# A four-layer gated cross-attention block: adapters projected in plain float32, and two reorderings around the second attention

**Trace summary.** One profiled execution on the slowest core, in us unless ns is written; L12 is line 12 of the kernel. 1 busy time (PEld: TensorE's weight loads), 2 busy tenths in 40 slices (PEclk: granted clock), 3 DMA queues, 4 the chain that ended last, 5 costly groups with the idle time before them and its releaser, 6 DMA issues.

```text
span 580.1 us, 7054 instructions
## 1 busy us (share of the span) xinstructions
PE 427.4 (74%) x2676; PEld 338.2 (58%) x2676; DVE 374.7 (65%) x698; ACT 210.8 (36%) x321; POOL 166.4 (29%) x178
## 2 busy tenths in 40 slices
PE   3647767965899987998999999977489982001276
PEld 2446756433555545866989989866368872000165
DVE  4376776447478894524544545467846668999965
ACT  3212211222577654324454444424245534111021
POOL 1040100039656520022122221102422205855300
PEclk9678986555599998977999999997779995555557
DMA  7500001001212110010111111010000000000002
GB/s 259 169 0 2 0 1 73 1 0 36 75 39 75 57 57 0 19 37 22 51 47 46 55 36 37 1 49 35 28 27 28 1 0 0 0 1 1 0 2 72
DMA packets 11992, 20.88 MB, mean 36 GB/s; under 512 B 1866, under 2 KB 6198, under 8 KB 11830
## 3 DMA queue, kind: packets, MB, share of 16 engines
q1 hardware_dynamic: 11958, 20.43, 10.7%
HBM read 19.31 MB, written 1.05 MB: 35 GB/s over the span
## 4 chain that ended last, share of the span: by engine, by line
PE 58%; DVE 25%; ACT 4%; POOL 4%; issue 4%; DMA 2%; SPq 1%; DVEq 0%; ACTq 0%; POOLq 0%
PE banks L1018 11%; PE banks L1019 11%; PE banks L1020 11%; PE banks L986 3%; PE banks L122 3%; PE banks L124 2%; PE banks L123 2%; DVE xn_all L182 2%; PE banks L702 2%; DVE stats L171 2%; PE banks L217 2%; DVE xt_lo L231 2%; DVE arena_f L835 2%; PE banks L704 2%; POOL rstd L195 2%
## 5 line engine op out<-in xcount | busy, mean ns | idle before, releaser
L1018 PE MATMUL banks<-arena_r 128*128 128x256 f32 x248 | 70.5, 284 | 1.4 <-DVE arena_f L1193 1.4
L1019 PE MATMUL banks<-arena_r 128*128 128x256 f32 x248 | 70.3, 283 | 0.0
L1020 PE MATMUL banks<-arena_r 128*128 128x256 f32 x248 | 70.2, 283 | 0.0
L1018 PE MATMUL banks<-xt_hi,arena_r 128*128 128x512 f32 x148 | 63.6, 430 | 8.2 <-DVE xt_lo L231 6.0
L1100 POOL TENSOR_TENSOR arena_r<-arena_f,arena_r 128x512 fp32r<-128x512 f32 x25 | 33.4, 1336 | 120.5 <-ACT arena_r L1116 120.5
L1182 DVE TENSOR_TENSOR arena_r<-arena_f,arena_r 128x1024 fp32r<-128x1024 f32 x25 | 35.1, 1404 | 50.5 <-ACT arena_r L1140 50.5
L1019 PE MATMUL banks<-xt_lo,arena_r 128*128 128x512 f32 x148 | 62.6, 423 | 0.0
L1020 PE MATMUL banks<-xt_hi,arena_r 128*128 128x512 f32 x148 | 61.7, 417 | 0.0
L193 POOL TENSOR_SCALAR veps<-mv 128x4 f32<-128x4 f32 (+2 forms) x17 | 3.9, 231 | 177.7 <-DVE mv L174 177.6
L835 DVE TENSOR_REDUCE arena_f<-banks 128x4 f32<-128x1024 f32 x32 | 38.6, 1216 | 17.4 <-PE banks L945 17.2
L1220 DVE TENSOR_TENSOR arena_f<-arena_f 128x1024 f32<-128x1024 f32 x22 | 27.0, 1225 | 35.4 <-ACT arena_f L1132 35.2
(11 more groups left out here) (242 smaller groups left out, 1008.0 us busy)
## 6 DMA issues: line engine op xcount, KB each, us to landing
arena_f<-in_l1f_w SPq DMA_DIRECT2D x25, 256.0 KB, 2.6
arena_f<-in_l1a_k SPq DMA_DIRECT2D x8, 512.0 KB, 3.6
arena_f<-in_l2f_w SPq DMA_DIRECT2D x6, 384.0 KB, 3.0
CT<-in_ctx_t SPq DMA_DIRECT2D x1, 1024.0 KB, 4.9
X<-in_x SPq DMA_DIRECT2D x2, 512.0 KB, 8.5
CN<-in_ctx SPq DMA_DIRECT2D x1, 1024.0 KB, 13.0
out_x<-X SPq DMA_DIRECT2D x2, 512.0 KB, 2.9
arena_f<-in_l0a_w SPq DMA_DIRECT2D x1, 768.0 KB, 8.3
```

The source lines that it names most:

```text
L1018: pe.matmul(out, ll, rh, start=start, stop=False, skip_group_check=True)
L1019: pe.matmul(out, lh, rl, start=False, stop=False, skip_group_check=True)
L1020: return pe.matmul(out, lh, rh, start=False, stop=stop, skip_group_check=True)
```

**Starting point.**

| what | value |
|---|---|
| time, median of 3 runs | 579.79 us (578.63 to 580.35) |
| the profiled execution's own time | 582.21 us |
| span of the profile | 580.1 us |
| TensorE clock granted, mean over the span | 0.809 of full speed |
| TensorE matmul busy | 427.4 us (74%) |
| VectorE busy | 374.7 us (65%) |
| ScalarE busy | 210.8 us (36%) |
| GpSimd busy | 166.4 us (29%) |
| chain that ended last, by engine | PE 58%, DVE 25%, ACT 4%, POOL 4%, issue 4%, DMA 2% |

**Task.**

```python
x = x + tanh(g_xattn[0]) * L0_xattn(layernorm(x), ctx, ...)
x = x + tanh(g_ffn[0])   * L0_ffn(layernorm(x), ...)          # adapters
x = x + tanh(g_xattn[1]) * L1_xattn(layernorm(x), ctx, ctx, gamma)
x = x + tanh(g_ffn[1])   * L1_ffn(layernorm(x), ...)          # experts
...
x = x + tanh(g_ffn[3])   * L3_ffn(layernorm(x), ...)          # adapters

def L0_ffn(x, Wr, br, Wd, bd, Wu, bu):        # 8 experts of rank 16, the best 2 are kept
    w = top-2 of softmax(x @ Wr + br + bonus), renormalized
    h = relu(einsum('btd,edr->betr', x, Wd) + bd)
    return einsum('bte,betd->btd', w, einsum('betr,erd->betd', h, Wu) + bu)

def L3_ffn(x, router_w, down, up):
    w = softmax over the top 2 of x @ router_w.T
    return x + einsum('bser,bse,erd->bsd', einsum('bsd,edr->bser', x, down), w, up)

def L1_xattn(q, k, v, gamma):                 # 8 heads of 16 over the 128 rows of x; 256 columns are the positions
    sm = softmax(einsum('bhdq,bhdl->bhql', q, k) / 4)
    return gamma * einsum('bhql,bhdl->bhdq', sm, v)
```

**Modification.** In both adapter stages the turned rows are kept in float32: ScalarE copies the whole group from its banks with one operation, and each tile and half is multiplied by the float32 weights in one matmul. The high and low parts, of the rows and of the weights, are gone. In the second layer's attention the last scores of odd steps (29 and 31) go to another pair of banks, so that their writing waits for the exponentials of two steps before. The three tiles of the second norm piece of the experts' head are scaled ahead of the last batch's reciprocal and addition, not behind it. The banks into which the experts' two groups are turned change places, and the arena's offsets grow.

```diff
@@ -102,12 +102,12 @@
 
 
 CONST_COLS = 2 * P + 20
-L1A_ARENA = 6200
-L1F_WEIGHTS = 17400
+L1A_ARENA = 8000
+L1F_WEIGHTS = 18400
 L1F_PARTS = 9216
 L2F_ARENA = 9400
 L2F_WEIGHTS = 15600
-ARENA_F = 19000
+ARENA_F = 20000
 ARENA_R = 13312
 
 
@@ -523,11 +523,9 @@
     s = lambda x: m.sem(f"{name}_{x}")
     gate = m.tg[:, 4:5] if first else m.tg[:, 7:8]
     norm = Norm(m, stage)
-    xt = Transposed(m, [[m.bank[4], m.bank[5]], [m.bank[6], m.bank[7]]], norm,
-                    lambda g, c: m.xt_hi[:, c, G * g:G * g + G, :], lambda g, c: m.xt_lo[:, c, G * g:G * g + G, :])
+    xt = m.work([P, KC, NB, P])
+    xt_banks = [m.banks2[2], m.banks2[3]]
     W = m.sb(f"{name}_w", [P, KC, ER + E])
-    W_hi = m.sb(f"{name}_w_hi", [P, KC, ER + E], F32R)
-    W_lo = m.sb(f"{name}_w_lo", [P, KC, ER + E], F32R)
     up = m.sb(f"{name}_up", [P, D])
     if first:
         bias = m.sb(f"{name}_bias", [P, ER + E])
@@ -549,7 +547,7 @@
     hidden = per_group([P, G, ER])
     hidden_t = per_group([P, G, P])
     weight_t = per_group([E, G, P])
-    loaded, w_parts, pads = s("loaded"), s("w_parts"), s("pads")
+    loaded, xt_raw, xt_ready, pads = s("loaded"), s("xt_raw"), s("xt"), s("pads")
     projected, proj_ready = s("projected"), s("proj")
     shifted_ready, exp_ready = s("shifted"), s("exp")
     hidden_ready = s("hidden")
@@ -568,10 +566,6 @@
 
 
     def gpsimd(pool):
-        pool.wait_ge(loaded, 16 * LOADS)
-        pool.tensor_copy(W_hi[:, :, :], W[:, :, :]).then_inc(w_parts, 1)
-        pool.wait_ge(w_parts, 1)
-        pool.tensor_tensor(W_lo[:, :, :], W[:, :, :], f(W_hi[:, :, :]), ALU.subtract).then_inc(w_parts, 1)
         norm.gpsimd(pool, 0)
         pool.wait_ge(norm.xn, norm.xn_at(G))
         for g in range(NG):
@@ -597,10 +591,13 @@
                 if first:
                     act.activation(weight_t[g][:, j, :], turn_bank(j)[0:E, D:D + P], ACT.Copy).then_inc(turned_ready, 1)
 
-        act.wait_ge(norm.xn, norm.xn_at(G))
-        xt.scalar(act, 0)
+        def turned_rows(g):
+            act.wait_ge(xt_raw, g + 1)
+            act.activation(xt[:, :, G * g:G * g + G, :], xt_banks[g][:, :].rearrange("p (c j n) -> p c j n", c=KC, j=G), ACT.Copy).then_inc(xt_ready, 1)
+
+        turned_rows(0)
         project(0)
-        xt.scalar(act, 1)
+        turned_rows(1)
         exponentials(0)
         project(1)
         turn(0)
@@ -659,7 +656,6 @@
                 dve.scalar_tensor_tensor(m.X[:, b, :], out_bank(j), gate, m.X[:, b, :], ALU.mult, ALU.add).then_inc(m.x_done, 1)
 
         norm.moments(dve, 1)
-        xt.vector(dve, 0)
         norm.scale(dve, 1, lambda j: xn[1][:, j, :])
         dve.wait_ge(loaded, 16 * LOADS)
         project(0)
@@ -668,7 +664,6 @@
             dve.wait_ge(norm.xn, norm.xn_at(NB))
             for b in range(NB):
                 m.step(dve.scalar_tensor_tensor(m.X[:, b, :], xn[b // G][:, b % G, :], gate, m.X[:, b, :], ALU.mult, ALU.add))
-        xt.vector(dve, 1)
         route(0)
         project(1)
         route(1)
@@ -679,11 +674,11 @@
 
     def tensor(pe):
         def project(g):
-            pe.wait_ge(xt.lo_ready, xt.lo_at(g + 1))
+            pe.wait_ge(xt_ready, g + 1)
             for j in range(G):
                 after(pe, proj_ready, G * (g - 1) + j + 1)
                 for c in range(KC):
-                    mm = split_matmul(pe, proj_bank(j), (m.xt_hi[:, c, G * g + j, :], m.xt_lo[:, c, G * g + j, :]), (W_hi[:, c, :], W_lo[:, c, :]), c == 0, c == KC - 1)
+                    mm = pe.matmul(proj_bank(j), xt[:, c, G * g + j, :], W[:, c, :], start=c == 0, stop=c == KC - 1)
                 mm.then_inc(projected, 1)
 
         def outputs(g):
@@ -704,11 +699,14 @@
                     mm = pe.matmul(out_bank(j), weight_t[g][:, j, :], up_bias[:, :], start=False, stop=True)
                 mm.then_inc(out_ready, 1)
 
-        pe.wait_ge(w_parts, 2)
         pe.wait_ge(loaded, 16 * LOADS)
         pe.wait_ge(m.x_done, m.x_at(stage, 0))
         for g in range(NG):
-            xt.tensor(pe, g, lambda j: xn[g][:, j, :])
+            pe.wait_ge(norm.xn, norm.xn_at(G * g + G))
+            for c in range(KC):
+                for j in range(G):
+                    mm = pe.transpose(xt_banks[g][:, (c * G + j) * P:(c * G + j + 1) * P], xn[g][:, j, c * P:(c + 1) * P], m.ident)
+            mm.then_inc(xt_raw, 1)
             project(g)
         for g in range(NG):
             outputs(g)
@@ -753,7 +751,8 @@
 
     score_banks = [m.banks2[2], m.banks2[3]]
     turned_bank = m.bank[6]
-    lowered_banks = m.banks2[0]
+    lowered_banks = lambda t: m.banks2[2] if t > STEPS - QUADS and t % 2 else m.banks2[0]
+    before = lambda t: t if t <= STEPS - QUADS else t - 1
     sums_bank = [m.bank[2], m.bank[3]]
     by_head = lambda banks: banks[:, :].rearrange("p (a c n) -> p a c n", a=2, c=KC)
     score_slot = (0, 0, 1, 1)
@@ -872,9 +871,9 @@
         row = lambda b: m.xn_all[:, b, :]
         following.piece_moments(dve, 1)
         m.early["low_rows"](dve)
+        following.piece_scale(dve, 1, row)
         reciprocals(NB - 1)
         add(NB - 1)
-        following.piece_scale(dve, 1, row)
 
     def scalar(act):
         act.wait_ge(sel_in, 32)
@@ -897,7 +896,7 @@
         def exps(t):
             act.wait_ge(lowered, t + 1)
             after(act, summed, (t - PB) // 2 + 1)
-            act.activation(probs[:, t % PB, :, :, :], by_head(lowered_banks), ACT.Exp, scale=0.25).then_inc(exp_ready, 1)
+            act.activation(probs[:, t % PB, :, :, :], by_head(lowered_banks(t)), ACT.Exp, scale=0.25).then_inc(exp_ready, 1)
 
         keys(0)
         queries(0)
@@ -958,8 +957,8 @@
                 pe.wait_ge(row_in, 32 * (b + 1))
             if t == 0:
                 pe.wait_ge(m.x_done, m.x_at(stage, 0))
-            after(pe, exp_ready, t)
-            out = by_head(lowered_banks)
+            after(pe, exp_ready, before(t))
+            out = by_head(lowered_banks(t))
             for c in range(KC):
                 for a in range(2):
                     rows = slice(64 * a, 64 * a + STACK + 1)
@@ -1030,7 +1029,7 @@
     WRING, PARTS, LAG = 3, 4, 2
     s = lambda x: m.sem(f"l1f_{x}")
     norm = Norm(m, stage)
-    xt = Transposed(m, [[m.bank[4], m.bank[5]], [m.bank[6], m.bank[7]]], norm,
+    xt = Transposed(m, [[m.bank[6], m.bank[7]], [m.bank[4], m.bank[5]]], norm,
                     lambda g, c: m.xt_hi[:, c, G * g:G * g + G, :], lambda g, c: m.xt_lo[:, c, G * g:G * g + G, :])
     gate = m.tg[:, 5:6]
     score = m.work([P, NB, E + 8])
```

**Predicted.** The prediction took TensorE and the two splitting steps to bound both adapter stages. Savings of 4.5 us in the last adapters, 4.3 in the first and 1.0 in attention and head sum to 9.8, giving 570.0 us, range 567.0 to 573.5.

**Effect.** Faster: a run takes 4.4% less time than it did.

The changed kernel took 555.7 us (median of 4 runs, 552.54 to 557.02) against 580.07 us before (578.63 to 584.71): 24.4 us less, a ratio of 0.9559 with a 95% interval of 0.9491 to 0.9626. The forecast was 570.0 us in a range of 567.0 to 573.5.

The account below looks back on a forecast made before the run.

Parts of the forecast that it names:

- 4.3 in the first adapters: First adapters: shorter waits and cheaper products save 4.3 us, below the last adapters' 4.5, as their first group ran partly faster.
- small risk, of about 1 us, in the last outputs: Last outputs: the milder way to slower, a lower clock there costing about 1 us; no separate chance given.
- The wait between turning and projecting: Both adapter stages: one copy of about 1.08 us replaces the two splitting steps, shrinking each 2.0 us hop by about 0.95.
- the price of one: Adapter projections: a float32 instruction of 136 columns costs 0.24 us, scaled from 0.45 us at 256 columns.
- their term: Adapter projections: 16 float32 instructions take 3.85 us where 24 split products took 5.18, 1.3 us less a group.
- The term of the last adapters: Last adapters: two groups, each with a shorter wait and cheaper products, save 4.5 us.
- nothing else takes over: Last adapters: the full 4.5 us counts, since routing of the first group ends before the second is projected.
- The attention and the head: Attention's end and experts' head: scaling moved and second pair of banks together save 1.0 us.
- the scaling of three tiles: Experts' head: scaling three tiles leaves the path, saving 0.97 us, though it may hold up the reciprocal a little.
- the second pair of banks: Attention's last scores: little gain, some 0.3 us, since TensorE fills those waits with products.
- The rival to slower: Adapter projections: float32 halves at about 0.7 us each, 11 us a group, time near 599 us; slower overall 0.03.

**Why the prediction was right in direction and wrong in size.**

The forecast was 570.0 us, 9.8 us less than before: 4.3 in the first adapters, 4.5 in the last ones, 1.0 in the attention and the experts' head. The kernel took 555.7 us instead of 580.07. The two profiles lie 26.6 us apart, 16.8 more than the forecast: 11.9 of these are in the first adapters (16.16 instead of 4.3) and 4.1 in the last ones (8.63 instead of 4.5); the attention's end and the head gave 0.3 us less than forecast, and the stretches that the forecast left out 1.1 us.

**The main cause.** The changed kernel runs its first adapters at TensorE's upper clock of 2.4 GHz, where the kernel before ran most of them at 1.2. Their outputs, which the change does not touch, fell from 22.98 to 13.56 us. That is 9.4 us of the 26.6 that separate the two profiles, and the clock also shortened the turning of the second group (1.92 to 1.09 us) and, beside the change of products, its projection (5.18 to 1.96). That the clock alone can pay this much was measured: with the split products kept and only useless float32 matmuls added in TensorE's two waits, the clock stayed up about 12 us longer, the first adapters took 29.95 us instead of 38.44, and the kernel 572.81 us instead of 582.76.

**The step that failed** was to price every instruction behind the projections at the clock of the old trace. The forecast said that the first group of the first adapters "ran partly at a higher clock", and by its 4.3 us it took the fall behind that, near 92 us, as given; it looked at the clock otherwise only as a small risk, of about 1 us, in the last outputs. What fell or rose there hung on what the change replaces. Before, the clock fell after a wait of 2.07 us and 2.2 us of split products, and it stayed down although TensorE was busy for whole stretches of 4 us.

**What the clock hung on** was taken apart by undoing either half of the change. The four combinations, by the stage's length in us in one profile each:

| products | wait before projecting | first adapters | last adapters |
|---|---|---|---|
| split | 2.0 us (before) | 38.44 | 30.02 |
| split | 1.1 us | 28.80 | 27.88 |
| float32 | 2.0 us | 25.16 | 24.83 |
| float32 | 1.1 us (changed) | 22.28 | 21.39 |

The products matter more. A second kernel with the changed adapters, its attention as before, had 23.47 and 21.83 us in its profile, so differences of about 1 us in this table are within the scatter. Counted over these five profiles: where TensorE came to a projection at the upper clock, the clock fell while it ran in three of four cases behind a wait of 2.0 us, and in one of eight behind 1.1 us. Of six float32 projections that ran at the lower clock, in whole or for the most part, each had the clock up again before its end or within 1 us of it; of seven split ones at the lower clock, of 5.18 us each, two of them in the kernel with the added matmuls, none raised it. So in these profiles the short wait made the fall rarer, and the float32 products ended it.

The times agree. With float32 products and the long wait the kernel took 560.43 us, against 582.76 for the kernel before on the same chip. With split products and the short wait it took 571.88 us, two executions near 568.3 and two near 575.6; in one of the shorter two the clock held until the outputs, fell there at 102 us and stayed down. In the last adapters of the changed kernel, which begin at the lower clock, the float32 products raised it at 538.6 us, at the end of one projection of 3.76 us. The Trainium skill ("TensorE: Matmul & The Clock Gate", Part 1) says of this clock that "the default state is throttled, and activity releases the throttle". The trace agrees as far as it goes: behind those float32 products the clock rose. That split products keep TensorE busy for longer (5.18 us) and do not release it is what these traces add.

**The terms that held.** The wait between turning and projecting fell from 2.0 to 1.11 us, 0.9 each time where 0.95 was forecast. At the lower clock a group's 16 float32 instructions took 3.76 us (3.85 forecast), so the price of one, scaled from the up projection's 256 columns, was right. With split products and the short wait the last adapters gained 2.14 us, close to twice the forecast saving of a wait. Only the products that ran at the upper clock (2.12 us) missed their term.

**The term of the last adapters** was 4.5 us and measured 8.63. The surplus is the earlier rise of the clock: turning the second group took 1.04 us instead of 1.92, and its projection 2.12 instead of the 3.85 forecast; the first group's up projection took 1.95 instead of 3.62. Of this last saving, 1.67 us, only part counts: what follows the second projection took 10.60 us to the end of the kernel, 1.1 us less than before (11.71). For a second step failed here. The forecast held that nothing else takes over, since the routing of the first group ends before the second is projected. The routing ended at 543.45 us, the second projection at 543.03. VectorE went from the first routing to the second and to the last additions without a pause, and the chain of waits runs on VectorE from 535.21 us to the end. By these rows a still faster projection would have gained little there.

**The attention and the head** were put at 1.0 us, 0.97 for the scaling of three tiles that leaves the path and 0.3 for the second pair of banks, less a little because the scaling may hold up the reciprocal. They gave 0.72 us at the end of the attention; with that part undone this stretch went back to 19.94 us from 19.21, against 19.93 before. The shares came out the other way round: the banks gave 0.6 us, and the scaling some 0.2, since the reciprocal now starts 0.8 us behind the last sums and not 0.1. The delay took back most of the 0.97.

**The rival to slower**, float32 halves that cannot overlap their weight loads and cost about 0.7 us each, did not occur: 16 of them in 2.12 us are 0.13 us each at the upper clock, and in 3.76 us 0.24 each at the lower. No row shows the 0.7.

What stays open is why the split products do not release the clock while they keep TensorE busy, and why the clock falls at different moments in executions of one kernel. That the changed kernel as a whole runs at a higher clock is no accident of one profile: its four executions had mean granted clocks of 0.839 to 0.854, the seven of the kernel before beside the experiments 0.802 to 0.815. How much of it a single execution gets is in part luck, as the two pairs of times with split products and the short wait show.

**What to carry to other kernels.**

Read the granted clock over the stage and what stood before each fall or rise before pricing a change by old durations: a short wait or another kind of product can change the price of everything behind it, here of outputs that nobody edited. Where the old trace shows a busy TensorE at the lower clock, the forecast should carry that stage at both levels, as two cases with chances. When one engine gets much faster, look up when the next engine on the path would be done with its own work: here VectorE's routing became the limit of the last adapters. An addition of useless matmuls in the suspected wait is a cheap way to measure what the clock alone is worth.

**What the runs showed that was not expected.**

- A fully busy TensorE does not always get its upper clock back: the outputs of the first adapters ran from 102 to 125 us before, busy for 3.82 to 4.00 of every 4 us up to 122 us, at 0.50 of full speed throughout. In the last adapters, whose outputs have no bias product of eight rows, the clock rose some 3.5 us after the up projection began. Whether that product is the reason was not measured.
- A split product of 136 columns took as long as one of 256 at the same clock (a pitch of 0.21 us at the lower clock for both), and a float32 instruction of 136 columns 0.23 us, so three split products cost more than the two instructions of one float32 matmul: 5.18 against 3.76 us a group.
